# Reordering the prologue of a cross-attention and mixture-of-experts kernel

## What was changed

Loads are issued on two queues, the sync engine's and ScalarE's, in another order: up_f goes ahead of the x and xT of batches 2 and 3, and sel_f behind them. On VectorE the statistics of x and the heads of batches 1 to 3 move behind pieces of batch 0. On ScalarE the weight casts change places with the exponentials. On GpSimd the subtraction for the first three up chunks (five before) comes before rstd2(0), and the rest waits for xn_lo of batch 0. On TensorE scores(1) stands ahead of transpose_prob(0), and scores(2) and scores(3) behind attend(1). The filler matmuls have 512 columns instead of 128, with other counts.

```diff
--- before.py
+++ after.py
@@ -30,7 +30,7 @@
 
 
 WHOLE = 2
-UP_FIRST = 5
+UP_FIRST = 3
 GATE0, GATE0_COPY = 1, 1
 
 
@@ -97,7 +97,7 @@
         rwT = pack_sb[:, D:]
         bout_sb = sb("bout_sb", [KEYS, D])
         mean_mat = sb("mean_mat", [P, P])
-        warm = sb("warm", [P, P], mybir.dt.bfloat16)
+        warm = sb("warm", [P, 512], mybir.dt.bfloat16)
         ident = sb("ident", [P, P])
         sel_f = sb("sel_f", [2 * N_ROUTED, C - 1, P])
         sel = sb("sel", [2 * N_ROUTED, C - 1, P], f32r)
@@ -232,17 +232,15 @@
         @block.sync
         def _(sp):
             sp.dma_start(ctxT[:, :], ctxT_in).then_inc(ld_ctx, 16)
-            sp.dma_start(x_sb[:, 0, :, :], x[0]).then_inc(ld_x0, 16)
             sp.dma_start(xT_sb[:, 0, :], xT[:, 0, :]).then_inc(ld_xT0, 16)
-            sp.dma_start(x_sb[:, 1, :, :], x[1]).then_inc(ld_x1, 16)
-            sp.dma_start(pack_sb[:, :], attn_pack).then_inc(ld_pack, 16)
             sp.dma_start(ident[:, :], identity).then_inc(ld_id, 16)
             sp.dma_start(bout_sb[:, :], b_out.to_broadcast([KEYS, D])).then_inc(ld_bout, 16)
+            sp.dma_start(x_sb[:, 1, :, :], x[1]).then_inc(ld_x1, 16)
             sp.dma_start(xT_sb[:, 1, :], xT[:, 1, :]).then_inc(ld_xT1, 16)
+            sp.dma_start(up_f[:, :, :], upT).then_inc(ld_up, 16)
             sp.dma_start(x_sb[:, 2:B, :, :], x[2:B].rearrange("b p j d -> p b j d")).then_inc(ld_x, 16)
+            sp.dma_start(xT_sb[:, 2:B, :], xT[:, 2:B, :]).then_inc(ld_xT, 16)
             sp.dma_start(sel_f[:, :, :], selector).then_inc(ld_sel, 16)
-            sp.dma_start(xT_sb[:, 2:B, :], xT[:, 2:B, :]).then_inc(ld_xT, 16)
-            sp.dma_start(up_f[:, :, :], upT).then_inc(ld_up, 16)
             sp.dma_start(down_f[:, :, :], downT).then_inc(ld_down, 16)
             for b in range(B):
                 for i, part in enumerate(parts(b)):
@@ -280,11 +278,12 @@
 
             rstd1(0)
             rstd1(1)
-            rstd1(2)
-            rstd2(0)
-            rstd1(3)
             pool.wait_ge(uphi_ready, 1)
             up_low(0, UP_FIRST)
+            rstd2(0)
+            rstd1(2)
+            rstd1(3)
+            pool.wait_ge(xnlo_ready, 1)
             pool.wait_ge(uphi_ready, 2)
             up_low(UP_FIRST, C)
             pool.wait_ge(dnhi_ready, 1)
@@ -299,6 +298,8 @@
 
         @block.scalar
         def _(act):
+            act.dma_start(x_sb[:, 0, :, :], x[0]).then_inc(ld_x0, 16)
+            act.dma_start(pack_sb[:, :], attn_pack).then_inc(ld_pack, 16)
             nc.scalar.preload_act_table(ACT.Exp)
 
             def softmax_exp(b):
@@ -342,18 +343,18 @@
 
             softmax_exp(0)
             copy_probT(0)
+            act.wait_ge(ld_up, 16)
+            up_high(0, UP_FIRST)
+            softmax_exp(1)
+            copy_probT(1)
+            up_high(UP_FIRST, C)
+            copy_xnT(0)
+            softmax_exp(2)
             act.wait_ge(ld_sel, 16)
             nc.scalar.copy(sel[:, :, :], sel_f[:, :, :]).then_inc(sel_ready, 1)
-            softmax_exp(1)
-            act.wait_ge(ld_up, 16)
-            up_high(0, UP_FIRST)
-            up_high(UP_FIRST, C)
-            copy_probT(1)
-            softmax_exp(2)
+            softmax_exp(3)
             act.wait_ge(ld_down, 16)
             nc.scalar.copy(down_hi[:, :, :], down_f[:, :, :]).then_inc(dnhi_ready, 1)
-            copy_xnT(0)
-            softmax_exp(3)
             router_exp(0)
             for g in range(N_CHUNKS + LAG + 2):
                 if g < N_CHUNKS:
@@ -499,22 +500,22 @@
             stats1(0)
             center_context(OTHER_KEYS, 2)
             attention_head(0)
-            stats1(1)
             dve.wait_ge(vproj_done, 1)
             dve.wait_ge(ld_bout, 16)
             nc.vector.tensor_tensor(vproj[:, :, :], tiles(up_ps[1], D)[0:KEYS, :, :],
                                     bout_sb[:, :].unsqueeze(1).to_broadcast([KEYS, B, D]),
                                     ALU.add).then_inc(vproj_ready, 1)
+            stats1(1)
             denominator(0)
-            stats1(2)
             attention_head(1)
             attention_out(0)
             stats2(0)
+            stats1(2)
+            normalize(0)
             attention_head(2)
+            split_xnT(0)
             stats1(3)
-            normalize(0)
             attention_head(3)
-            split_xnT(0)
             router_choose(0)
             router_gate(0)
             denominator(1)
@@ -672,10 +673,10 @@
             def keep_warm(n):
 
                 for _ in range(n):
-                    nc.tensor.matmul(down_ps[:, 0:P], warm[:, :], warm[:, :], start=True, stop=True)
+                    nc.tensor.matmul(down_ps[:, :], warm[:, 0:P], warm[:, :], start=True, stop=True)
 
             pe.wait_ge(warm_ready, 1)
-            keep_warm(20)
+            keep_warm(6)
             pe.wait_ge(mean_ready, 1)
             pe.wait_ge(ld_ctx, 16)
             for keys, ps in zip((FIRST_KEYS, OTHER_KEYS), kbar_ps):
@@ -684,6 +685,7 @@
             keep_warm(2)
             pe.wait_ge(kc_ready, 1)
             scores(0)
+            keep_warm(1)
             pe.wait_ge(kc_ready, 2)
 
 
@@ -692,19 +694,22 @@
                 last = nc.tensor.matmul(tiles(up_ps[1], D)[0:KEYS, b, :], ctxT[:, b * KEYS:(b + 1) * KEYS], woT,
                                         start=True, stop=True)
             last.then_inc(vproj_done, 1)
+            scores(1)
+            keep_warm(3)
             transpose_prob(0)
-            scores(1)
+            keep_warm(3)
+            attend(0)
+            keep_warm(4)
+            transpose_prob(1)
+            keep_warm(3)
+            attend(1)
+            keep_warm(3)
+            scores(2)
+            transpose_xn(0)
+            scores(3)
             keep_warm(2)
-            attend(0)
-            scores(2)
-            scores(3)
-            transpose_prob(1)
+            logits(0)
             keep_warm(4)
-            attend(1)
-            keep_warm(5)
-            transpose_xn(0)
-            keep_warm(1)
-            logits(0)
             pe.wait_ge(prob_tiles, J * B)
             for g in range(N_CHUNKS + LAG + 3):
                 if (b := stage_batch(g, PROBT)) is not None:
```

## The computation

```python
def _L0_xattn_ref(query, key, value, W_out, b_out):
    scores = jnp.einsum('bqd,bkd->bqk', query, key) * scale      # scale = 1/sqrt(128)
    attn = jax.nn.softmax(scores, axis=-1)
    ctx = jnp.einsum('bqk,bkd->bqd', attn, value)
    return jnp.einsum('bqd,ed->bqe', ctx, W_out) + b_out

def _L0_ffn_ref(x, shared_up, shared_down, routed_up, routed_down, router_w):
    up_s = jnp.einsum('th,seh->tse', xt, shared_up)
    shared = jnp.einsum('tse,she->th', jax.nn.gelu(up_s, approximate=False), shared_down)
    probs = jax.nn.softmax(xt @ router_w.T, axis=-1)
    topk_p, topk_i = jax.lax.top_k(probs, TOP_K)
    gate = jnp.zeros_like(probs).at[jnp.arange(xt.shape[0])[:, None], topk_i].add(topk_p)
    up_r = jnp.einsum('th,reh->tre', xt, routed_up)
    act = jax.nn.gelu(up_r, approximate=False) * gate[:, :, None]
    routed = jnp.einsum('tre,rhe->th', act, routed_down)
    return (shared + routed).reshape(b, s, h)

x = x + _L0_xattn_ref(_layernorm(x), ctx_1024, ctx_1024, W_out, b_out)
x = x + _L0_ffn_ref(_layernorm(x), shared_up, shared_down, routed_up, routed_down, router_w)
```

## Where the time went without the edit

| | |
|---|---|
| time, median of 3 runs | 119.52 us (118.9 to 124.05) |
| span of the profiled execution | 117.5 us |
| busy: TensorE matmul / VectorE / ScalarE / GpSimd | 104.8 / 85.7 / 58.2 / 59.7 us |
| start of the first up matmul of the loop | 24.47 us |
| HBM read | 3.74 MB |

### Its profile

How to read it: one execution, slowest core, us unless ns; L and a number is a source line. 1 busy time by engine, 2 the same in 40 slices (tenths; PEclk the granted TensorE clock), 3 DMA queues, 4 the chain that set the end, 5 groups by cost and what they waited for, 6 DMA issues and landing times.

```text
span 117.5 us, 1560 instructions
## 1 busy us (share of the span) xinstructions
PE 104.8 (89%) x452; PEld 70.6 (60%) x452; DVE 85.7 (73%) x263; ACT 58.2 (50%) x100; POOL 59.7 (51%) x62
## 2 busy tenths in 40 slices
PE   6689699669989999995699999999999999999980
PEld 6467587655546775652466767656676665656630
DVE  0554997899799999899857886948998954625502
ACT  4033885557534890835124973546449756444020
POOL 2134459900984803749453446498436387666000
PEclk9999955556999999999558999999999999999999
DMA  4899800000000000000000002000000110000202
GB/s 104 248 231 325 345 30 0 0 0 0 0 0 0 0 0 0 6 3 3 0 0 0 0 0 89 0 3 0 6 0 0 50 40 0 0 3 0 89 0 89
DMA packets 2576, 4.88 MB, mean 42 GB/s; under 512 B 283, under 2 KB 1000, under 8 KB 2568
## 3 DMA queue, kind: packets, MB, share of 16 engines
q1 hardware_dynamic: 2568, 4.79, 12.7%
HBM read 3.74 MB, written 1.05 MB: 41 GB/s over the span
## 4 chain that ended last, share of the span: by engine, by line
PE 62%; DVE 15%; DMA 7%; issue 4%; SPq 4%; POOL 3%; ACT 2%; DVEq 0%; POOLq 0%
PE down L653 10%; PE gb L642 9%; DMA xT_sb<-xT_dram 7%; PE up L625 6%; PE up L627 6%; PE up L626 6%; PE down L654 6%; PE down L655 6%; DVE xn_lo L440 4%; DVE xn L432 4%; PE bank_c L589 3%; POOL lo_r L226 2%; DVE gated_r L537 2%; PE bank_a L612 2%; PE bank_b L597 2%
## 5 line engine op out<-in xcount | busy, mean ns | idle before, releaser
L226 POOL TENSOR_TENSOR lo_r<-gated_r,hi_r 128x512 fp32r<-128x512 f32 x30 | 38.8, 1299 | 28.3 <-DVE hi_r L219 17.8
L537 DVE TENSOR_TENSOR gated_r<-act_r,gb 128x512 f32<-128x512 f32 x32 | 21.7, 681 | 12.8 <-PE gb L642 11.1
L374 ACT ACTIVATE act_r<-up 128x512 f32<-128x512 f32 x36 | 21.4, 596 | 15.9 <-PE up L627 15.1
L625 PE MATMUL up<-xn_hi,up_hi 128*128 128x512 f32 x36 | 17.1, 475 | 1.7 <-DVE xn_lo L440 1.7
L653 PE MATMUL down<-hi_r,down_hi 128*128 128x512 f32 x34 | 16.7, 492 | 0.0
L642 PE MATMUL gb<-gateT,sel 32*128 32x512 f32 x32 | 16.2, 505 | 0.0
L627 PE MATMUL up<-xn_hi,up_lo 128*128 128x512 f32 x36 | 15.1, 421 | 0.0
L626 PE MATMUL up<-xn_lo,up_hi 128*128 128x512 f32 x36 | 15.1, 420 | 0.0
L654 PE MATMUL down<-hi_r,down_lo 128*128 128x512 f32 x34 | 13.6, 401 | 0.0
L655 PE MATMUL down<-lo_r,down_hi 128*128 128x512 f32 x34 | 13.6, 400 | 0.0
L219 ACT CAST hi_r<-gated_r 128x512 fp32r<-128x512 f32 x11 | 6.8, 620 | 13.0 <-DVE gated_r L537 13.0
(11 more groups left out here) (83 smaller groups left out, 159.1 us busy)
## 6 DMA issues: line engine op xcount, KB each, us to landing
out_dram<-x SPq DMA_DIRECT2D x3, 256.0 KB, 2.0
up_f<-upT_dram SPq DMA_DIRECT2D x1, 576.0 KB, 8.2
down_f<-downT_dram SPq DMA_DIRECT2D x1, 576.0 KB, 9.1
x_sb<-x_dram SPq DMA_DIRECT2D x2, 256.0 KB, 3.5
xT_sb<-xT_dram SPq DMA_DIRECT2D x2, 256.0 KB, 4.9
x_sb<-x_dram SPq DMA_DIRECT2D x1, 512.0 KB, 7.0
xT_sb<-xT_dram SPq DMA_DIRECT2D x1, 512.0 KB, 7.7
out_dram<-x SPq DMA_DIRECT2D x2, 128.0 KB, 1.8
```

Of the source, the lines that this page charges most:

```text
L226: subtract(lo_r[:, g % N_PARTS, :], source(g), hi_r[:, g % N_PARTS, :].bitcast(f32), ALU.subtract).then_inc(done, 1)
L374: nc.scalar.activation(act_r[:, g % N_ACT, :], up_ps[g % 2][:, :], ACT.Gelu).then_inc(act_chunks, 1)
L537: nc.vector.tensor_tensor(gated_r[:, r % N_GATED, :], act_r[:, g % N_ACT, :], gb_ps[r % 2][:, :], ALU.mult).then_inc(gated_chunks, 1)
L625: nc.tensor.matmul(up_ps[g % 2][:, :], up_hi[:, c, :], xn_hi[:, b, :], start=True, stop=False)
```

## Measured

The edit cost 2.3% of the run time.

The changed kernel took 121.9 us. That is 1.0227 times the time of the kernel before (95% interval 1.0145 to 1.0309): slower clear of noise, by about 2%. The forecast was 117.0 us, from 119.5.

What follows compares the result with a forecast made beforehand. Until the loop's first up projection a chain of latencies, not one engine, was taken as the bound; 119.5 - 2.0 (carried through the loop) - 0.5 (clock) = 117.0 us, range 114.4 to 119.6.

Steps and rivals of the forecast that it cites:

- VectorE's xn_lo is freed of GpSimd's company and ends 5.6 us earlier: Front of batch 0: x1 starts at about 12.2 us (13.09 before), xn_lo ends at 18.7 (24.33 before), 5.6 us won.
- About 4.0 us are given back in series before the first up: Behind xn_lo: batch 3's statistics, rstd, nbias and exp follow in series; first up at about 22.8 us, 1.7 earlier.
- So the gates come about 2 us earlier: Before the loop: with the down_hi cast ahead of router_exp, gates about 2 us earlier, GpSimd's low parts 2 to 2.5.
- The collision: VectorE's xn_lo took 3.00 us beside GpSimd's down_lo; GpSimd would hold its large subtractions back until xn_lo is done.
- The loop is unchanged and dense and carries the shift on: Main loop: unchanged and dense from its start, it should carry about 2 us of gain on.
- Fillers of 512 columns hold the clock longer, for some 0.5 us: TensorE's clock, at half from about 15 to 28 us: wide fillers hold it longer, some 0.5 us on the path.
- scores(1) ahead, fillers ahead of ready work and postponed subtractions give about 120.0: Strongest way to no gain: scores(1) waits for xT, fillers queue ahead, up_lo/down_lo hold first down; 120.0 us; slower 0.08.
- A clock that also stays up later in the loop gives 114.5: Loop, favourable case: TensorE's clock also stays up later in the loop, total 114.5 us; no separate chance given.

## Afterwards

### Why the prediction was wrong

The changed kernel took 121.9 us and not 117.0. The main cause: batch 0's gates are done later, and the main loop cannot go on without them; TensorE waits 1.8 us for them. Its first matmul that spreads a gate (gb) starts at 33.4 us, against 29.1 before. The split of batch 0 (its last piece is xn_lo) does end 3.6 us earlier, but from there to the gates it is 10.4 us instead of 2.8. Of these 7.6 us about 4.2 are VectorE's work for batch 3, which now stands ahead of the router's first instruction, 1.1 lie between that instruction and gnum, the product that forms the gates, where ScalarE casts the down weights ahead of the router's exponential, and 2.2 are gnum, which takes 2.46 us beside GpSimd's down_lo instead of 0.22. With only the router's exponential moved ahead of the cast the kernel took 119.8 us, and the unchanged copy of it in the same session 122.9. With the statistics of batch 3 also moved ahead of the split it took 119.4 us.

- **"VectorE's xn_lo is freed of GpSimd's company and ends 5.6 us earlier": right in kind, too large.** xn_lo took 0.69 us instead of 3.00 and ended 3.6 us earlier. The start of x1 for batch 0 had been put at 12.2 us and was 13.75, later than before (13.09). Two things held it. The scores of batch 1, now ahead of the transposes of batch 0, waited for their load until 9.69 us, and three wide fillers behind them took 0.65 us more of the chain; with the scores put back and three fillers gone x1 began at 12.38 us. And the centring matmul began at 4.28 us instead of 3.23. The context landed 3.4 us after its issue (2.3 before), while the first batch's x came on the other queue. The six wide fillers ended at 4.18 us, but they are not what held it: with narrow ones TensorE waited 2.10 us for the context and the matmul began at 4.36 us.
- **"About 4.0 us are given back in series before the first up": the right links, one mis-sized.** From xn_lo to the first up matmul it was 5.7 us. The forecast took 0.2 us for nbias, the bias of batch 3's exponentials. It waited 1.1 us for rstd, which the forecast had counted, and then took 1.68 us because up_lo, GpSimd's subtraction for the up weights, ran beside it. The first up came at 26.4 us, not 22.8; before it was 24.5.
- **"So the gates come about 2 us earlier": this is the step that failed.** They came 3.9 us later (31.10 against 27.16). The forecast counted the work for batch 3 behind xn_lo as a delay of the first up matmul, but gave the gates no such delay, although on VectorE the router stands behind the same work: its first instruction came 4.1 us behind xn_lo, before right behind it. The forecast had also named the cast of the down weights ahead of the router's exponential, but never added the links behind it, nor asked what that cast sets free. The exponential waited for the exponentials of batch 3 and then 1.04 us for the cast. The cast then released down_lo on GpSimd, which ran for 2.63 us over gnum, and gnum took 2.46 us instead of 0.22. When GpSimd was made to wait with down_lo until the gates were done, gnum took 0.21 us, the gates moved up 2.2 us against xn_lo, and the kernel took 121.4 us, 1.5 less than the changed one, though on another chip.
- **The collision had been seen and was taken as removed.** The forecast noted that GpSimd's large subtractions were held back until xn_lo was done, and read that as a gain. They were moved, not removed: up_lo (1.80 us) and down_lo (2.63 us) now lay over two short instructions that the loop waits for. The Trainium skill, page "SBUF — State Buffer", section "Who interferes with whom", says that a VectorE instruction with two SBUF inputs contends with a GpSimd instruction that reads SBUF, and that the pair of ports which the two engines share is an exclusive lock. The trace agrees: nbias and gnum both read two SBUF tiles, and each ended within 0.1 us behind the GpSimd instruction beside it.
- **"The loop is unchanged and dense and carries the shift on": right where the clock is alike.** With GpSimd's down_lo held back until the gates the first gb came 1.9 us later than before the change and the last one 2.0 us later. The changed kernel's 4.3 us at the first gb became 8.1 at the fifth, since it ran the first loop steps at half clock, and 3.6 behind 66 us, since the half-clock stretch that the kernel before had at 56 to 63 us did not come. So the 3.6 us between the two spans are the late start and two clock effects that nearly cancel, and that they do is chance as far as the runs show.
- **"Fillers of 512 columns hold the clock longer, for some 0.5 us": right for the front alone.** TensorE kept 2.4 GHz through the front, until it idled for the last probabilities (4.6 us, to 26.4 us). The granted clock reads 0.50 from 24 us, and it stayed there for 20 us, well into the loop. With the same counts at 128 columns the kernel took 126.8 us, 3.9 us more. So with these counts the width is worth far more than was counted; the kernel before had 20 fillers at the start, and what wide ones would do there was not tried.
- **"scores(1) ahead, fillers ahead of ready work and postponed subtractions give about 120.0": the risk was named, and over 2% slower had a chance of 0.08.** It was closest to what happened, but short of the measured 121.9 us. The late scores were real. The postponed subtractions were real too, but they struck through nbias and gnum and so through the gates, and not through the first down matmul, as the forecast had it.
- **"A clock that also stays up later in the loop gives 114.5": half of it came.** The stretch at 56 to 63 us was gone and gave about 4.5 us back, but 3.8 us had been lost to the half clock at the start of the loop.

What stays open: with the router's exponential and the statistics of batch 3 both moved ahead, the gates ended at 26.9 us, as before the change, but the kernel (119.4 us) still wasn't faster than before (117.2 and 119.2). In its trace ScalarE then holds the start of the loop: behind the exponentials of batch 3 come the cast of the down weights and the load of the GELU table, and the first GELU starts at 27.96 us, before at 26.31. No run tested this. Nor does a run separate, in the times of the variants, the earlier gates from the clock that came with them.

### What to carry to other kernels

When work is moved behind a milestone, add up the whole chain from that milestone to the next consumer, engine by engine, in the new order; a gain at the milestone says nothing on the loop behind it. A large instruction held back from one victim falls on the next one: look for which short instruction stands beside it on the critical path. Compare variants step by step through a dense stage and with the clock beside it: equal lengths of the whole stage can hide a loss and a gain that cancel.

### What the runs showed of the hardware

- Small VectorE instructions with two SBUF inputs were held for the whole GpSimd subtraction beside them: nbias (128x4) 0.16 us alone and 1.68 us beside up_lo, gnum (128x64) 0.22 us alone and 2.46 us beside down_lo.
- In the kernel with narrow fillers the granted clock read 1.00 from 32 to 42 us while matmuls of 512 columns followed each other at 0.43 us, and at 0.23 us later in the same loop. In the kernel before the same matmuls are 0.43 us apart where the granted clock reads 0.50 (1.2 GHz), and 0.24 us where it reads 1.00 (2.4 GHz), so this stretch ran at 1.2 GHz. The Trainium skill, page "TensorE: Matmul & The Clock Gate", section "Seeing it yourself", warns that the clock's trace events have been seen to be unreliable, and this run agrees.
- What half clock cost in the loop, by its gate-spreading matmuls: from the first to the 5th it was 11.1 us at half clock, 7.3 us in the kernel before and 7.6 us in the first trace of the changed kernel, both near full clock. From the 11th to the 14th it was 13.1 us in the kernel before, with its half-clock stretch of 56 to 63 us, and 9.0 us in the changed one without.
- One and the same program had its half clock in different places in two executions: in the second trace of the changed kernel from 23.6 to 44 us and nowhere else, in the first one for about 3 us near 28 to 31 us and again from about 62 to 79.5 us.
